# Two operand tables of the VectorE products move from SBUF to PSUM in a four-hop graph kernel

### Which function is being tuned?

```python
e_sum = segment_sum(e2, dst2)              # 50,000 directed edges, 4 heads
e2 = e2 / e_sum[dst2]
e3 = where(src3 == dst3, 0, e3)
def f(y):                                  # y: nodes x 4 heads x 32 features
    return segment_sum(y[src3] * e3, dst3)
k1 = f(x)
k2 = f(x + k1 / 3)
k3 = f(x + (k2 - k1 / 3))
k4 = f(x + (k1 - k2 + k3))
y = x + 0.125 * (k1 + 3 * (k2 + k3) + k4)
out = layernorm(x1 + y)
```

### Which lines change?

`wt` and `inv` become views of PSUM: the eight banks are allocated as one tensor, `wt` lies in banks 0 to 3 and `inv` in banks 4 to 7, each 1568 of 2048 floats per partition. The two small matmul results that lay in bank 0 move to bank 7 and to a free part of bank 3. `wt` is written only after the last read of the layer-norm stage's banks. The guard against zero sums now works in place on `e_sum`, and the reciprocal reads `e_sum` and writes `inv`. In each batch the product `zt<-gx,wt` and the product `us<-zt,inv` thus read one operand from SBUF and one from PSUM. The loops of the hops are otherwise unchanged; `cont`, `tp`, `us`, `zt` and `tn` stay in SBUF.

```diff
-        bank = [ctx.enter_context(nc.psum_tensor(f"bank{i}", [128, 512], F32)) for i in range(8)]
+        psum = ctx.enter_context(nc.psum_tensor("psum", [128, 4096], F32))
+        bank = [psum[:, i * 512:(i + 1) * 512] for i in range(8)]
...
-        wt = sb("wt", [128, C, H])
-        inv = sb("inv", [128, C, H])
+
+        wt = psum[:, 0:C * H].rearrange("p (c h) -> p c h", h=H)
+        inv = psum[:, 2048:2048 + C * H].rearrange("p (c h) -> p c h", h=H)
+        carry = bank[3][:, 384:384 + D]
...
-                pe.matmul(bank[0][:, 0:H], chain[:, :], e_last[:, :], start=True, stop=True).then_inc(last_done, 1)
+                pe.matmul(bank[7][:, 0:H], chain[:, :], e_last[:, :], start=True, stop=True).then_inc(last_done, 1)
...
                 v.wait_ge(wt_set, 11)
-                v.tensor_tensor(wt[:, :, :], edge_s[:, :, 1:1 + H], differ[:, :].unsqueeze(2).to_broadcast([128, C, H]),
+                v.wait_ge(n_res, NCH + 1)
+                v.tensor_tensor(wt, edge_s[:, :, 1:1 + H], differ[:, :].unsqueeze(2).to_broadcast([128, C, H]),
                                 ALU.mult).then_inc(wt_set, 1)
                 v.wait_ge(last_done, 1)
-                v.tensor_copy(e_carry[:, :], bank[0][:, 0:H]).then_inc(wt_set, 1)
+                v.tensor_copy(e_carry[:, :], bank[7][:, 0:H]).then_inc(wt_set, 1)
...
-                v.scalar_tensor_tensor(inv[:, :, :].rearrange("p c h -> p h c"), e_sum[:, :, :], 0.0, e_sum[:, :, :],
+                v.scalar_tensor_tensor(e_sum[:, :, :], e_sum[:, :, :], 0.0, e_sum[:, :, :],
                                        ALU.is_equal, ALU.add).then_inc(wt_set, 1)
                 v.wait_ge(wt_set, 18)
-                v.reciprocal(inv[:, :, :], inv[:, :, :]).then_inc(wt_set, 1)
+                v.reciprocal(inv.rearrange("p c h -> p h c"), e_sum[:, :, :]).then_inc(wt_set, 1)
...
-                    pe.matmul(bank[0][:, 0:D], chain[:, :], zt[(NB - 1) % 2][:, B - 1, :], start=True, stop=True
+                    pe.matmul(carry, chain[:, :], zt[(NB - 1) % 2][:, B - 1, :], start=True, stop=True
...
-                                    bank[0][:, 0:D].rearrange("p (h f) -> p h f", h=H),
+                                    carry.rearrange("p (h f) -> p h f", h=H),
```

### What did one profiled run look like?

The page is one execution under the profiler, slowest core; times in us unless marked ns, Lnnn a source line. Parts: engine busy times, 40 slices in busy tenths (PEclk is TensorE's granted clock), DMA queues, the critical chain, the costliest instruction groups (busy, mean ns, idle before and its releaser), DMA issues. The chain is left out here.

```text
span 4610.7 us, 25791 instructions
## 1 busy us (share of the span) xinstructions
PE 942.7 (20%) x5636; PEld 773.5 (17%) x5636; DVE 2435.8 (53%) x7329; ACT 609.1 (13%) x1752; POOL 3150.8 (68%) x2952
## 2 busy tenths in 40 slices
PE   0264666666667710000000000000000000000000
PEld 0123656666545500000000000000000000000000
DVE  5895444444459911455545555455564555543333
ACT  0001111111147710000000000000000000003333
POOL 0003778777767775777767777677776777767776
PEclk9997877877889955555555555555555555555555
DMA  8002333333358810333335555455554444445555
GB/s 250 12 1 45 69 65 64 66 69 65 64 149 257 251 41 3 89 99 99 96 100 183 183 187 192 150 183 189 191 183 149 143 138 142 143 120 159 156 160 142
DMA packets 294505, 581.90 MB, mean 126 GB/s; under 512 B 118824, under 2 KB 147294, under 8 KB 294349
## 3 DMA queue, kind: packets, MB, share of 16 engines
q1 hardware_dynamic: 172669, 383.36, 24.4%
q0 software_dynamic: 116128, 169.55, 17.9%
q10 hardware_dynamic: 5552, 27.34, 1.8%
HBM read 332.26 MB, written 247.75 MB: 126 GB/s over the span
## 5 line engine op out<-in xcount | busy, mean ns | idle before, releaser
L1004 POOL DMA_INDIRECT gx<-u,far_row x1176 | 1285.3, 1093 | 391.4 <-issue 357.6
L1056 DVE SCALAR_TENSOR_TENSOR zt<-zt,cont 128x128 f32<-128x128 f32 x1564 | 550.8, 352 | 55.5
L1046 DVE SCALAR_TENSOR_TENSOR zt<-gx,wt 128x1024 f32<-128x1024 f32 x147 | 180.4, 1227 | 677.6 <-DMA gx<-u,far_row 677.6
L1004 POOL DMA_INDIRECT gx<-x,far_i x392 | 404.9, 1033 | 147.6 <-issue 119.2
L552 POOL DMA_INDIRECT xs<-in_x_dram,node_idx x196 | 194.2, 991 | 451.4 <-POOLq L175 392.0
L800 POOL DMA_INDIRECT edge_s<-edge_d,edge_id x392 | 377.2, 962 | 138.9 <-issue 130.1
L1021 PE MATMUL bank<-zt,chain 128*128 128x128 f32 x8 | 3.2, 502 | 2261.1 <-DVE zt L1056 2261.1
L1128 POOL DMA_INDIRECT o_ag<-total,fin_idx x390 | 369.0, 946 | 129.8 <-issue 118.6
L1021 PEld LDWEIGHTS bank<-zt,chain 128*128 128x128 f32 x8 | 2.0, 312 | 2262.1 <-DVE zt L1056 2262.1
L544 POOL DMA_INDIRECT agg<-summed,sc_idx x196 | 316.1, 1613 | 83.1 <-issue 56.7
L734 ACT ACTIVATE o_log_v<-o_mv,eps_t 128x6 f32<-128x6 f32 x66 | 19.8, 299 | 2046.7 <-DVE o_mv L727 2046.7
(11 more groups left out here) (182 smaller groups left out, 3182.0 us busy)
## 6 DMA issues: line engine op xcount, KB each, us to landing
u<-us SPq DMA_DIRECT2D x147, 512.0 KB, 2.6
total<-tn SPq DMA_DIRECT2D x147, 512.0 KB, 3.3
tp<-total SPq DMA_DIRECT2D x98, 512.0 KB, 5.3
agg<-zero ACTq DMA_DIRECT2D x49, 544.5 KB
ag<-agg SPq DMA_DIRECT2D x65, 396.0 KB
x<-normed SPq DMA_DIRECT2D x65, 387.0 KB
o_xc<-x SPq DMA_DIRECT2D x65, 387.0 KB, 4.9
tp<-u SPq DMA_DIRECT2D x49, 512.0 KB, 5.9
```

The source lines that it names most:

```text
L1004: g.indirect_dma_start(gx[b % 4][:, j * width:(j + 1) * width], None, source[:, :], bass.IndirectOffsetOnAxis(ap=idx[:, c:c + 1], axis=0)) ...
L1046: v.scalar_tensor_tensor(by_head(z), by_head(gxv(b % 4)), 1.0, per_head(wt, cs), ALU.mult, ALU.mult).then_inc(z_set, 1)
L1056: v.scalar_tensor_tensor(z[:, j, :], prev, cont[:, c:c + 1], z[:, j, :], ALU.mult, ALU.add).then_inc(run_set, 1)
```

### How fast was the old version?

| | us |
|---|---|
| time, median of 3 runs (4599.41 to 4603.88) | 4599.75 |
| the profiled execution's own time | 4612.89 |
| its span | 4610.7 |
| POOL (GpSimd) busy | 3150.8 (68%) |
| DVE (VectorE) busy | 2435.8 (53%) |
| first hop, first to last gather issue | 1849.0 to 2372.2 |
| hops two to four, first to last gather issue | 2395.6 to 4083.5 |

### What was predicted before the run?

The prediction took GpSimd's gather issues to bound the hops. From 4600 us it took off holds of 175 us (hops two to four) and 35 us (first), and added 62 us for the add: 4452 us, between 4415 and 4505.

### Faster or slower?

The edit saved 3.5% of the run time.

| | before | after |
|---|---|---|
| time, median, us | 4601.07 (10 runs) | 4440.49 (9 runs) |
| lowest to highest, us | 4592.53 to 4624.87 | 4437.68 to 4471.16 |
| ratio | | 0.9654 (95% interval 0.9634 to 0.9675) |
| profiled execution, span, us | 4610.7 | 4443.3 |

The changed kernel is faster by 160.6 us. The page after, costliest groups (line of the kernel, engine, operation, count, then busy time in us, mean of one in ns, and the engine's idle time before them); the first and the third line answer to the earlier trace rows.

What follows compares the result with a forecast made beforehand.

Steps and rivals of the forecast that it cites:

- GpSimd sets the pace: In the hops, GpSimd issues gathers about 0.30 us apart, waiting for nothing shown; VectorE idles 4.71 us before its first product.
- the two SBUF operands matter: In the hops, a long VectorE operation with two SBUF operands holds one issue; excess 175 us hops two to four, 35 first.
- The term for what comes back: In hops two to four, the add of `tn` would hold an issue 0.42 us in each of 147 batches, 62 us.
- any long operation that keeps one large operand in SBUF holds an issue: Rival for the products: all stalls stay and grow as PSUM lengthens both by 0.1 us; near 4630 us; slower had chance 0.02.
- only the add meets the issues at an unlucky place: Rival for the add of `tn`: it gives back up to 1.1 us per batch, near 4550 us; no separate chance given.

### Why was the prediction right?

The kernel went from 4601.07 to 4440.49 us (ratio 0.9654); 4452 us was predicted, with a range from 4415 to 4505. The change put two tables that VectorE's products read in every batch, the edge weights `wt` and the reciprocal sums `inv`, into PSUM.

**The cause.** While one of VectorE's long operations reads two tensors from SBUF, GpSimd's issue of an indirect DMA that begins under it is held until that operation ends; with one of the two in PSUM it is not. In the hops GpSimd's issues set the pace, so each hold is lost time. The holds, each issue's time over the 0.944 us of an undisturbed one, added up to 210.1 us before and 53.7 us after, and the difference, 156.4 us, is the gain but for 4 us, of which 2.4 us come from the shorter preparation of the tables.

**That GpSimd sets the pace** was read from gaps of 0.30 us between issues that wait for nothing, with VectorE idle before its first product of a batch. This held in every kernel tried: in each, the change in time was within about 5 us of the change in the sum of the holds, which ran from 42 to 203 us.

**That the two SBUF operands matter, and not the length or the amount read,** was argued from one pair of lines in an earlier stage, where an operation with one PSUM operand ran beside an undisturbed issue. It was shown on the chip from both sides. With the second operand of the remaining add, that of the running total `tn`, also taken from PSUM (which leaves the total out of the result), the add lasts as long as before (1222 ns) and the time falls by another 38.9 us, to 4401.6 us. With both tables left in SBUF and each product cut into four, the same data is read, VectorE works longer, and the time falls by 97.6 us, because each hold now ends with a quarter. The Trainium skill, page "SBUF — State Buffer", says in its section "Who interferes with whom" that a VectorE instruction with two SBUF inputs contends with a GpSimd instruction that reads SBUF, and in its section "Summary: rules for kernel authors" that the second one to issue is fully blocked until the first finishes. The traces agree where VectorE came first: 1.89 us for an issue of 0.94 us, freed with the end of the product. Where the issue came first they show no block for its whole length: beside issues that started from 0.11 us before the add to 0.02 us after its start, the add took 1.276 us at most against 1.226 us. That an indirect DMA's issue counts among the instructions that read SBUF is inferred here; its row indices are in SBUF, but no run moved them.

**The term for what comes back** was the mis-sized one. The prediction said that once the products hold nothing, the add of `tn`, which held only 16.9 us before, would meet an issue at a worse place and hold 0.42 us in each of 147 batches, 62 us. The mechanism was right: the add alone held for 43.6 us after the change. The size was taken from the place of one batch. Over the 147 batches the place varies, the add's mean hold is 43.6 / 147 = 0.30 us, and 45 of 143 issues beside it were not held at all, because they started before the add or within 0.02 us of its start. The prediction had nothing for the 7.7 us that the short operations held which add up the runs, nor for the 2.8 us left in the first hop; with these, 53.7 us stand where 62 were put, so that an error of 18 us on the add shrank to 8 by luck. The 8 us and the 2.4 us of preparation make most of the 11.5 us by which the forecast was high.

**That holds are tied together** is the part with the most to learn. Before, the add held an issue for just 0.1 us in 143 of 144 cases, because the product with `inv` had just released an issue, and the next one started about 0.25 us before the add's end. With `wt` alone in PSUM the kernel took 4497.3 us, less than the separate costs in the trace before would give (4523 us). With `inv` alone in PSUM it took 4563.9 us, far more than they would give (4487 us): the product with `inv` released 84.6 us, and the add, not touched, took 100.3 us where it had taken 16.9. The separate gains, 104.3 and 37.7 us, add up to 142.0 us, less than the 160.6 us of both together.

**The rivals of the prediction.** One was that any long operation that keeps one large operand in SBUF holds an issue, so that the time rises to 4630 us. The result itself excludes it for these operations: both products still take 1220 ns and hold nothing. The other was that only the add meets the issues at an unlucky place and gives back up to 1.1 us a batch, for 4550 us. With both tables in PSUM it gave back 0.30 us a batch; with `inv` alone in PSUM it came near to that rival, with 0.68 us a batch and 4563.9 us.

### What carries over to other kernels?

Where GpSimd issues indirect DMAs one after another and sets the pace, look for issues that are longer than the shortest (here 0.94 us), see which VectorE operation runs at their start, and take one of its two SBUF operands away to PSUM; where there is no room in PSUM, cutting the operation into pieces gave over half of it here (97.6 of 160.6 us, with each product cut into four). A table of small factors that is computed once and read in every batch suits idle PSUM banks. Do not price a hold by its own share of the trace: the steps between issues are fixed, so that freeing one operation moves the issues to another place under the next, and only the sum of what is still held after a walk along the steps (here 1.244 us each) tells the gain. The walk must go through many batches: that through one batch gave 62 us for the add, and 43.6 us were measured.

### What did the runs show of the hardware?

- A hold by a long VectorE operation with two SBUF operands lasts until its end, less about 0.13 us from the issue's start: 0.95, 0.62, 0.34 and 0.73 us were worked out from four pairs of lines, and 0.95, 0.62, 0.35 and 0.73 us measured. The 0.13 us were taken from the first pair; with both tables in PSUM, all 98 issues that the add held came out within 0.012 us.
- Only an issue that starts after the operation is held. With both tables in PSUM, the issues that started up to 0.02 us after the add, or before it, took their 0.94 us, and the add was the one to grow, by at most 0.05 us.
- The short operations of 128 elements (353 ns), also with two SBUF operands, hold few issues and briefly. In hops two to four they held 12 of 303 issues before and 78 of 343 with both tables in PSUM, 1.1 and 7.7 us in all. The held ones started 0.10 to 0.20 us after the short operation did, and were held by 0.13 us at most.
- An operation of 1024 elements with its second operand in PSUM takes as long as with both in SBUF (1221 against 1227 ns), also where the PSUM operand is a table broadcast over 32 elements. The last reductions of the preparation, which read `inv` with a stride, took 0.56 us from PSUM and 0.85 us from SBUF.
- Two large SBUF operands are not the only thing that holds an issue. In an early stage of the kernel before, an issue beside a comparison that reads one tensor of 512 integers from SBUF and a factor per partition took 1.15 us:

```profile
447.64 1.47 DVE L643 TENSOR_SCALAR same<-key_row,key 128x512 f32<-128x512 int32 x3
448.38 1.15 POOL L556 DMA_INDIRECT xd<-in_x_dram,node_idx  x1 [0.30 <-issue]
```

  All 13 issues of these gathers that ran beside this comparison were held, by 0.12 to 0.21 us. No run changed it, so its cause is not shown.
